# Clearing the accumulators on ScalarE and splitting the expert weights on VectorE instead of GpSimd

## The chip, the core and the metric

The kernel runs on one core of a Trainium2 chip. The metric is the device time of one execution in microseconds (us). The core has five engines with instruction queues of their own: TensorE (PE, matrix products), VectorE (DVE), ScalarE (ACT), GpSimd (POOL) and SyncE (SP, which here issues DMA). They run side by side and meet only through semaphores.

## The reference

One layer of a graph network over 6250 nodes of 256 features and 100,000 edges (`src`, `dst`): a normalisation, a gated graph convolution and a linear attention that are added, and then a mixture of 8 experts of which each node uses 2.

```python
xn = layernorm(x)
# graph part: means over the edges in both directions, then a gated update
input_in  = segment_mean((xn @ W_in.T  + b_in)[src],  dst)
input_out = segment_mean((xn @ W_out.T + b_out)[dst], src)
gi = concat(input_in, input_out) @ W_ih.T + b_ih;  gh = xn @ W_hh.T + b_hh
r, i = sigmoid(gi_r + gh_r), sigmoid(gi_i + gh_i);  n = tanh(gi_n + r * gh_n)
x = x + (1 - i) * xn + i * n + linear_attention(xn)
# expert part
xf = layernorm(x);  idx = top_2(xf @ Wg + bg)
h = gelu(einsum(xf, W1) + b1);  y = einsum(h, W2) + b2       # 8 experts
x = x + sum of y over the two experts of idx
```

## The kernel before

Nodes are taken in 49 blocks of 128 (`NBLK`). The program is a row of blocks of code; at the end of each all engines meet. In the order of time they are: `constants`, `normalise` and `weights` (0 to 183 us), `aggregate` and `last_gather` (183 us to the middle of the span), `update`, `route` (to 3147), `sort_tokens` (3147.8 to 3252), `experts` (to 3690) and `combine`.

`aggregate` sums the rows of neighbours. The edges are sorted by target block in four chunks (two per direction) and every sort has the same steps: `begin` unpacks the edge numbers (in the first sort L1086 and L1087, once the three edge loads are in), `count` and `merge` alternate between VectorE, which makes masks (L541) and writes positions (L609), and TensorE; between them come the `bases`, small steps on VectorE; `spread` writes one-hot matrices (L630, L637; one third of L637's share is made by ScalarE, L1051 and L1055, which waits for the slots of this sort); `fold` ends with the row numbers `other` (L807) and raises `decoded`. Then GpSimd fetches the rows by indirect DMA (L964, two per unit of 256 edges), TensorE sums them with one-hot matrices, and VectorE adds the sums to the accumulators `acc` (L987), 2 x 49 x 258 columns in every partition. While it does so it sorts the next chunk. The first sort has nothing beside it. `acc` has to be zero before the first L987; that is what the semaphore `cleared` stands for. Both clears are GpSimd's in the kernel before.

`sort_tokens` sorts the 12,500 pairs of node and expert by expert, in the same steps with smaller tiles (names `x_`, 98 columns): counts, bases (L565 to L598), eight merges, slots (L616 to L620), a spread of 98 columns in 14 groups of 7, and then L1720 to L1733, which make `tokens` and `home`, the row numbers with which `experts` gathers and scatters. Beside it the expert weights are loaded and split in a high and a low part, since the products are made in a reduced form of float32 three times: SyncE loads 16 pieces of 128x1024 (`raw`, 512 KB, L1651), ScalarE writes the high part (L1661), and GpSimd subtracts it from the raw piece, which gives the low part (L1666). `raw` has four buffers (`RAWS`): the load of piece n waits until the low part of piece n − 4 is made (`wlo`). In `experts` ScalarE copies the first indices from `tokens` (L1830), and GpSimd gathers.

Of the kernel before, what the change touches and what calls it, by code (L numbers as in the profile page):

```python
# [18 lines left out]
F32 = mybir.dt.float32  # L19
# [8 lines left out]
P = 128  # L28
NODES = 6250
D = 256  # L30
NBLK = -(-NODES // P)
# [6 lines left out]
NEXP = 8  # L38
# [25 lines left out]
ACOLS = D + 2  # L64
# [5 lines left out]
RAWS = 4  # L70
# [74 lines left out]
def pairs(n, eng, body, first=0):  # L145

    m = (n - first) // 2
    if m:
        with eng.Fori(0, m) as j:
            for k in range(2):  # L150
                body(j * 2 + (first + k), k)
    if (n - first) % 2:
        body(n - 1, 0)


def cycle(n, m, eng, body, first=0):

    rounds = (n - first) // m
    with eng.Fori(0, rounds) as j:
        for k in range(m):  # L160
            body(j * m + (first + k), k)
    for b in range(first + rounds * m, n):
        body(b, b % m)


def normalise(nc, A, T, V, s):

    ctx = ExitStack()
    with ctx:
# [56 lines left out]
        def _(dve):  # L226
# [22 lines left out]
            def low(b, k):  # L249
                dve.wait_ge(hi_ok, b + 1)  # L250
                nc.vector.tensor_tensor(xlo[:, k, :], XN[:, bass.ds(b, 1), :].rearrange("p o f -> p (o f)"),
                                        xhi[:, k, 0:D].bitcast(F32), ALU.subtract).then_inc(lo_ok, 1)
            cycle(NBLK, SLOTS, dve, low)

            dve.wait_ge(mm, 1)
# [751 lines left out]
def aggregate(nc, A, T, G, acc, s):  # L1007
# [5 lines left out]
    with ctx:  # L1013
# [8 lines left out]
        off_ok, ends_in, cleared = s("g_off"), s("g_ends"), s("g_cleared")  # L1022

        @block.sync
        def _(sp):
            dst, src = (a.rearrange("(p c) -> p c", p=EP) for a in (A.dst, A.src))
            sp.dma_start(ends[0:EP, :], dst).then_inc(ends_in, 16)
            for t, h in ((R.slot_i, 0), (R.tile_i, 1)):
                sp.dma_start(t[0:EP, :], src[:, h * CC:(h + 1) * CC]).then_inc(ends_in, 16)

            for ch in range(NCH - 1):
                G.relay(nc, sp, ch)

        @block.gpsimd
        def _(pool):
            half = NBLK * ACOLS
            nc.gpsimd.memset(acc[:, 0:half], 0.0).then_inc(cleared, 1)
            nc.gpsimd.memset(acc[:, half:], 0.0).then_inc(cleared, 1)
            for ch in range(NCH - 1):
                G.gathers(nc, pool, A, ch)  # L1040

        @block.scalar
        def _(act):
            act.wait_ge(cleared, 3)

            act.wait_ge(R.slots_ok, 1)
            off = G.apart[0:EP, :, :, :].rearrange("p a b c -> p (a b c)")[:, 0:ETILES]
            with act.Fori(0, len(range(ACT_SLOT, CC, R_RING))) as i:
                g = i * R_RING + ACT_SLOT
                act.wait_ge(R.helpers[ACT_SLOT], i * R_RING + R_RING)  # L1050
                nc.scalar.activation(off, T.ramp16[0:EP, 0:ETILES], ACT.Square, bias=R.col[0:EP, bass.ds(g, 1)],  # L1051
                                     scale=-1.0).then_inc(off_ok, 1)
                act.wait_ge(off_ok, i + 1)
                act.wait_ge(R.hot_used, g + 1)
                nc.scalar.activation(R.to_tile[0:EP, ACT_SLOT, 0, :], off, ACT.Relu, bias=one[0:EP, :],  # L1055
                                     scale=-1.0).then_inc(R.helpers[ACT_SLOT], R_RING)
            act.wait_ge(R.helpers[ACT_SLOT], len(range(ACT_SLOT, CC, R_RING)) * R_RING + R_RING)
            act.wait_ge(decoded, 1)

            for ch in range(NCH - 1):  # L1060
                if ch:
                    act.wait_ge(decoded, ch + 1)
                with act.Fori(ch * ROUNDS, (ch + 1) * ROUNDS) as i:
                    for q in range(RING):
                        G.one_hot(nc, act, T, ch, i * RING + q, q)
# [558 lines left out]
class ExpertWeights:  # L1624
# [35 lines left out]
            act.wait_ge(self.raw_in[n % RAWS], 16 * (n // RAWS + 1))  # L1660
            nc.scalar.copy(self.part(n, 0), self.raw[:, n % RAWS, :]).then_inc(self.whi, 1)  # L1661

    def low(self, nc, pool):
        for n in range(2 * NEXP):
            pool.wait_ge(self.whi, n + 1)
            nc.gpsimd.tensor_tensor(self.part(n, 1), self.raw[:, n % RAWS, :], self.part(n, 0).bitcast(F32),  # L1666
                                    ALU.subtract).then_inc(self.wlo, 1)


def sort_tokens(nc, A, T, E, s):  # L1670

    ctx = ExitStack()
    with ctx:
        def sb(name, shape, dt=F32):
            return ctx.enter_context(nc.sbuf_tensor(name, shape, dt))
        token = sb("token", [P, 2 * NBLK], I32)
        high = sb("high", [P, 2 * NBLK], I32)
        low_part = sb("low_part", [P, XTILES])
        flat = sb("flat", [P, XTILES])
        spare = sb("spare", [P, XTILES], I32)  # L1680
        PERX = 7
        R = Sort(nc, ctx, s, "x", P, 2 * NBLK, NEXP, XTILES, NEXP, NEXP, PERX, 2 * NBLK // PERX, together=XPAIR)
        E.buffers(nc, ctx)
        block = ctx.enter_context(nc.Block())
        tok_ok = s("x_tok")

        @block.sync
        def _(sp):
            E.load(sp, A)

        @block.scalar
        def _(act):
            E.high(nc, act)

        @block.gpsimd
        def _(pool):
            nc.gpsimd.iota(token[:, :], pattern=[[P, 2 * NBLK]], base=1, channel_multiplier=1).then_inc(tok_ok, 1)
            nc.gpsimd.iota(spare[:, :], pattern=[[P, XTILES]], base=NBLK * P + 1, channel_multiplier=1).then_inc(tok_ok, 1)
            E.low(nc, pool)

        @block.vector
        def _(dve):
            c = T.dve_chain
            sort = SortDVE(nc, dve, T, R)
            nc.vector.memset(T.tokens[:, XTILES:], 0)
            c.after(dve, nc.vector.tensor_copy(R.key[:, :], T.expert[:, :]))
            cycle(NEXP, MASKS, dve, lambda b, k: sort.count(0, b, k))

            dve.wait_ge(tok_ok, 2)
            c.after(dve, nc.vector.tensor_scalar(high[:, :], token[:, :], LOW, None, ALU.arith_shift_right))  # L1710
            c.after(dve, nc.vector.tensor_copy(R.part1, high[:, :]))
            c.after(dve, nc.vector.tensor_scalar(token[:, :], token[:, :], (1 << LOW) - 1, None, ALU.bitwise_and))
            c.after(dve, nc.vector.tensor_copy(R.part0, token[:, :]))
            for j in range(4):
                sort.bases(0, j, T.xtable[0:1, 0:XTILES], 0)
            cycle(NEXP, MASKS, dve, lambda b, k: sort.merge(0, b, k))
            sort.slots(0)
            pairs(R.n_group, dve, lambda g, k: sort.spread(0, g, PERX, k))
            dve.wait_ge(R.done, 1)
            c.after(dve, nc.vector.tensor_copy(low_part[:, :], R.pp[0][:, 0:XTILES]))  # L1720
            c.after(dve, nc.vector.scalar_tensor_tensor(out=flat[:, :], in0=R.pp[1][:, 0:XTILES],
                                                        scalar=float(1 << LOW), in1=low_part[:, :],
                                                        op0=ALU.mult, op1=ALU.add))

            c.after(dve, nc.vector.tensor_scalar(low_part[:, :], flat[:, :], float(NBLK * P), -float(NBLK * P),
                                                 ALU.is_gt, ALU.mult))
            c.after(dve, nc.vector.tensor_tensor(flat[:, :], flat[:, :], low_part[:, :], ALU.add))
            c.after(dve, nc.vector.tensor_scalar(T.tokens[:, 0:XTILES], flat[:, :], 1.0, 0.0, ALU.subtract, ALU.max))

            c.after(dve, nc.vector.tensor_copy(low_part[:, :], spare[:, :]))  # L1730
            c.after(dve, nc.vector.scalar_tensor_tensor(out=low_part[:, :], in0=flat[:, :], scalar=0.0, in1=low_part[:, :],
                                                        op0=ALU.is_equal, op1=ALU.mult))
            c.after(dve, nc.vector.scalar_tensor_tensor(out=T.home[:, 0:XTILES], in0=flat[:, :], scalar=1.0,  # L1733
                                                        in1=low_part[:, :], op0=ALU.subtract, op1=ALU.add))

        @block.tensor
        def _(pe):
            sort = SortPE(nc, pe, T, R)
            sort.open_count()
            cycle(NEXP, MASKS, pe, lambda b, k: sort.count(0, b, k))  # L1740
            for j in range(4):
                sort.bases(0, j)
            cycle(NEXP, MASKS, pe, lambda b, k: sort.merge(0, b, k))
            sort.open_spread(0)
            pairs(R.n_group, pe, lambda g, k: sort.spread(0, g, PERX, k))
            sort.close_spread()
# [316 lines left out]
```

## Time and profile before

| | |
|---|---|
| runs of the kernel before | 3709.35 us median of 3 (3706.73 to 3711.0) |
| the profiled execution | 3699.48 us, span of its instructions 3697.5 us |
| busy share: TensorE, VectorE, GpSimd, ScalarE | 77%, 67%, 55%, 49% |
| mean granted TensorE clock | 0.887 of full |
| DMA | 579.2 MB, mean 157 GB/s |

The profile is of one execution. A row of the order of time has the start, the time taken, the engine, the line and the operation with what it writes and reads; several like instructions in a row are merged (x5), and their time is then that of all. In brackets stands how long the engine was idle before it and what ended that. The duration of an instruction holds what it waited for inside the engine.

### The profile page before, as it was taken

What the parts mean: (1) busy time and instruction counts of PE and PEld (TensorE: products, weight loads), DVE (VectorE), ACT (ScalarE), POOL (GpSimd) and SP (SyncE); (2) the same over time, 40 slices, a digit from 0 to 9 for tenths busy, and PEclk for the clock granted to TensorE, in tenths of its full rate; (3) what the DMA queues carried; (4) which work ended last, traced back from release to release, by engine and by line L of the source; (5) the groups of instructions that cost most, each with busy time, mean ns of one, the idle gap of its engine ahead of it and who ended that gap; (6) DMA issues with size and microseconds to landing.
All of it is one profiled execution on the core that took longest, in us unless ns stands there. A gap on an engine that the chain in (4) does not pass through costs nothing. (4 is left out here: it accounts for less than half of the span.)

```text
span 3697.5 us, 81282 instructions
## 1 busy us (share of the span) xinstructions
PE 2845.6 (77%) x14287; PEld 1809.9 (49%) x14288; DVE 2487.3 (67%) x6521; ACT 1794.1 (49%) x4092; POOL 2031.4 (55%) x1999
## 2 busy tenths in 40 slices
PE   3558987888867888867888867777769998279984
PEld 3312224444444444444444445556547777179884
DVE  5379997899857899857899943333427774954442
ACT  1105864555554555554555555555553332156662
POOL 1020005677765677775677767666663330458884
PEclk9769998999968999968999968888959996589997
DMA  6100005677765677775677768888874552334445
GB/s 212 41 9 0 0 15 155 177 201 201 199 192 145 175 201 200 200 193 144 177 201 201 199 176 255 270 276 274 276 225 153 168 170 96 103 58 74 74 73 110
DMA packets 219151, 579.20 MB, mean 157 GB/s; under 512 B 36485, under 2 KB 80211, under 8 KB 218448
## 3 DMA queue, kind: packets, MB, share of 16 engines
q0 software_dynamic: 148192, 446.07, 45.6%
q1 hardware_dynamic: 56496, 90.64, 7.5%
q10 hardware_dynamic: 14400, 41.79, 3.0%
q8 instruction: 23, 0.38, 0.0%
q14 instruction: 40, 0.33, 0.0%
HBM read 512.21 MB, written 72.51 MB: 158 GB/s over the span
## 5 line engine op out<-in xcount | busy, mean ns | idle before, releaser
L964 POOL DMA_INDIRECT rows<-split_rows,other x1568 | 1528.3, 975 | 1021.9 <-issue 406.8
L972 ACT ACTIVATE apart<-ramp,minus 128x128 f32<-128x128 f32 x1952 | 677.2, 394 | 943.7 <-PE gps L1002 916.7
L1000 PE MATMUL gps<-rows,hot 128*128 x1952 | 677.2, 362 | 431.3 <-SPq L948 159.2
L712 PE MATMUL e_pp<-e_to_tile,e_to_slot 125*128 125x488 f16 x3200 | 842.9, 376 | 24.7 <-DVE e_to_tile L637 11.3
L987 DVE TENSOR_TENSOR acc<-acc,gps 128x258 f32 x976 | 411.1, 421 | 588.5 <-PE gps L1002 563.5
L1000 PEld LDWEIGHTS gps<-rows,hot 128*128 128x128 f32 x1952 | 410.0, 210 | 791.5 <-issue 786.3
L630 DVE SCALAR_TENSOR_TENSOR e_to_slot<-ramp,e_colsum,e_parts 125x256 f16<-125x256 f16 x1600 | 749.2, 475 | 2.9 <-DVE e_before L620 2.2
L1002 PE MATMUL gps<-rows,hot 128*128 x1952 | 580.0, 311 | 0.0
L637 DVE TENSOR_SCALAR e_to_tile<-ramp,e_before 125x488 f16<-125x488 f16 x1467 | 518.8, 354 | 0.0
L976 ACT ACTIVATE hot<-apart,g_one 128x256 fp32r<-128x256 f32 x976 | 496.3, 509 | 31.6
L712 PEld LDWEIGHTS e_pp<-e_to_tile,e_to_slot 125*128 125x128 f16 x3200 | 214.9, 98 | 418.7 <-DVE e_to_tile L637 278.8
L1002 PEld LDWEIGHTS gps<-rows,hot 128*128 128x128 f32 x1952 | 417.1, 214 | 5.0
L1821 POOL DMA_INDIRECT x_rows<-y,xhome x112 | 204.1, 1822 | 64.7 <-issue 35.3
L609 DVE COPY_PREDICATED e_pos<-e_mask,e_pp 125x400 f32<-125x400 uint16 x224 | 135.6, 606 | 51.7 <-PE e_pp L697 40.9
L1807 POOL DMA_INDIRECT xrows<-x_rows,xidx x112 | 114.5, 1022 | 96.7 <-ACT xidx L1830 62.9
L1051 ACT ACTIVATE apart<-ramp,e_before 125x488 f32<-125x488 f16 x133 | 93.4, 702 | 150.1 <-DVEq L621 132.3
L541 DVE TENSOR_SCALAR e_mask<-e_key,ramp 125x400 f16<-125x400 f16 x452 | 137.7, 325 | 23.3 <-PE e_pa L660 17.5
L1889 DVE TENSOR_TENSOR y<-epy,b 128x256 f32<-128x256 f32 x112 | 42.2, 419 | 165.0 <-DMA x_rows<-y,xhome 164.1
L1486 PE MATMUL upo<-whi,thi 128*128 128x512 f32 (+1 forms) x392 | 143.0, 365 | 0.0
L1384 POOL TENSOR_TENSOR uxn<-uparts 128x256 f32<-128x256 f32 x49 | 34.6, 705 | 194.0 <-DMA ux<-in_x_dram 193.9
L1916 PE MATMUL eph<-xth,w1h_st 128*128 128x256 f32 x448 | 132.6, 296 | 0.0
L1488 PE MATMUL upo<-whi,tlo 128*128 128x512 f32 (+1 forms) x392 | 132.2, 337 | 0.0
(347 smaller groups left out, 4591.3 us busy)
## 6 DMA issues: line engine op xcount, KB each, us to landing
rows<-split_rows,other POOLq DMA_INDIRECT x1568
pre_rows<-bpre ACTq DMA_DIRECT2D x49, 512.0 KB, 4.6
upre<-pre_rows SPq DMA_DIRECT2D x49, 512.0 KB, 3.7
split_rows<-both SPq DMA_DIRECT2D x49, 257.0 KB, 3.2
bparts<-split_rows ACTq DMA_DIRECT2D x49, 257.0 KB, 6.5
uparts<-split_rows SPq DMA_DIRECT2D x49, 257.0 KB, 3.7
raw<-in_w_dram SPq DMA_DIRECT2D x16, 512.0 KB, 4.4
x_rows<-acc SPq DMA_DIRECT2D x49, 128.0 KB, 1.7
```

Source lines behind the costliest of these rows:

```text
L541: return self.nc.vector.tensor_scalar(R.mask[0:n, k, :], R.key[0:n, :], self.T.ramp32[0:n, bass.ds(b, 1)], None, ALU.is_equal).then_inc(R. ...
L630: last = nc.vector.scalar_tensor_tensor(out=R.to_slot[0:m, k, j, :, :], in0=T.ramp16[0:m, 0:P].unsqueeze(1).to_broadcast([m, 2, P]), scala ...
L637: last = nc.vector.tensor_scalar(R.to_tile[0:m, k, j, :], T.ramp16[0:m, 0:R.tiles], R.col[0:m, e], None, ALU.is_equal)
L712: last = self.nc.tensor.matmul(R.pp[q][:, 0:R.tiles], R.to_slot[0:m, k, j, q, :], R.to_tile[0:m, k, j, :], start=False, stop=False)
L964: nc.gpsimd.indirect_dma_start(out=self.rows[:, at:at + SPLIT].bitcast(F32), out_offset=None, in_=A.split_dram[:, :], in_offset=bass.Indir ...
L972: last = nc.scalar.activation(self.apart[:, q % 2, g, :], T.ramp32[:, :], ACT.Square, bias=self.minus[:, ch % 2, bass.ds(t, 1)])
L976: nc.scalar.activation(self.hot[:, q % 2, :, :], self.apart[:, q % 2, :, :], ACT.Relu, bias=self.one[:, :], scale=-1.0).then_inc(self.hot_ ...
L987: nc.vector.tensor_tensor(a, a, self.ps[:, q % 2, 0:ACOLS], ALU.add).then_inc(self.added, 1)
L1000: nc.tensor.matmul(self.ps[:, q % 2, 0:ACOLS], w, self.rows[:, bass.ds(at + g * SPLIT, ACOLS)], start=g == 0, stop=False)
L1002: last = nc.tensor.matmul(self.ps[:, q % 2, 0:D], w, self.rows[:, bass.ds(at + (g * SPLIT + ACOLS), D)], start=False, stop=g == UNIT - 1)
L1486: nc.tensor.matmul(out, thi[:, k, q, :], part(W.hi, o, q), start=False, stop=False)
L1821: nc.gpsimd.indirect_dma_start(out=A.x1_dram[:, :], out_offset=bass.IndirectOffsetOnAxis(ap=home_st[:, q, g:g + 1], axis=0), in_=y[:, q % ...
```

## The change

Two pieces of work leave GpSimd. The two memsets of `acc` are now two copies on ScalarE, which read a tile of zeros that is broadcast over the 49 blocks; ScalarE issues them first in `aggregate`, before it waits. The low parts of the expert weights are now made by VectorE, in its own queue between the steps of the sort of tokens: pieces 0 to 3 behind the bases, 4 to 7 behind the slots, 8 to 15 behind the spread. Loads and high parts stay as they were, with the same four buffers. From here on lines of the changed kernel stand one to four higher than those of the kernel before.

```diff
@@ aggregate
         @block.gpsimd
         def _(pool):
-            half = NBLK * ACOLS
-            nc.gpsimd.memset(acc[:, 0:half], 0.0).then_inc(cleared, 1)
-            nc.gpsimd.memset(acc[:, half:], 0.0).then_inc(cleared, 1)
             for ch in range(NCH - 1):
                 G.gathers(nc, pool, A, ch)
 
         @block.scalar
         def _(act):
+            rows = acc[:, :].rearrange("p (b c) -> p b c", c=ACOLS)
+            for h in range(2):
+                nc.scalar.copy(rows[:, h * NBLK:(h + 1) * NBLK, :],
+                               T.zeros16[:, 0:ACOLS].unsqueeze(1).to_broadcast([P, NBLK, ACOLS])).then_inc(cleared, 1)
             act.wait_ge(cleared, 3)
@@ ExpertWeights
-    def low(self, nc, pool):
-        for n in range(2 * NEXP):
-            pool.wait_ge(self.whi, n + 1)
-            nc.gpsimd.tensor_tensor(self.part(n, 1), self.raw[:, n % RAWS, :], self.part(n, 0).bitcast(F32),
+    def low(self, nc, dve, n0, n1):
+        for n in range(n0, n1):
+            dve.wait_ge(self.whi, n + 1)
+            nc.vector.tensor_tensor(self.part(n, 1), self.raw[:, n % RAWS, :], self.part(n, 0).bitcast(F32),
                                     ALU.subtract).then_inc(self.wlo, 1)
@@ sort_tokens
         def _(pool):
...
-            E.low(nc, pool)
 
         @block.vector
         def _(dve):
...
             for j in range(4):
                 sort.bases(0, j, T.xtable[0:1, 0:XTILES], 0)
+            E.low(nc, dve, 0, RAWS)
             cycle(NEXP, MASKS, dve, lambda b, k: sort.merge(0, b, k))
             sort.slots(0)
+            E.low(nc, dve, RAWS, 2 * RAWS)
             pairs(R.n_group, dve, lambda g, k: sort.spread(0, g, PERX, k))
+            E.low(nc, dve, 2 * RAWS, 2 * NEXP)
             dve.wait_ge(R.done, 1)
```

What GpSimd has in its queue where `aggregate` begins, before (−) and now; the gathers wait for the first sort:

```order
 L169 UNCONDITIONAL_BRANCH
 L1034 UNCONDITIONAL_BRANCH
-L1037 MEMSET acc 128x12642
-L1038 MEMSET acc 128x12642
 L964 DMA rows<-split_rows,other 128x514 x1176
```

Both memsets are gone, and nothing else in that queue moved. ScalarE's queue of the changed kernel at the same place, from the last of `weights` to the first of its share of the first spread:

```order
L368 ACTIVATE whi<-WF 128x1024 x5
L336 UNCONDITIONAL_BRANCH
L1039 UNCONDITIONAL_BRANCH
L1043 CAST acc<-zeros 128x12642 x2
L1049 UNCONDITIONAL_BRANCH
L1049 ISA
L1052 ISA
L1052 ACTIVATE apart<-ramp,e_before 125x488
```

The two copies stand ahead of everything that ScalarE does in `aggregate`, and they are the only rows added. VectorE's queue of the changed kernel in the sort of tokens, from the end of the slots to the first one-hot matrices of the spread:

```order
L619 TENSOR_SCALAR x_tile_i<-x_slot_i 128x98
L620 CAST x_before<-x_tile_i 128x98
L1667 TENSOR_TENSOR w1l<-raw,w1h 128x1024
L1667 TENSOR_TENSOR w2l<-raw,w2h 128x1024
L1667 TENSOR_TENSOR w1l<-raw,w1h 128x1024
L1667 TENSOR_TENSOR w2l<-raw,w2h 128x1024
L149 UNCONDITIONAL_BRANCH
L149 ISA
L630 ISA
L630 SCALAR_TENSOR_TENSOR x_to_slot<-ramp,x_colsum,x_parts 128x256
```

The four rows L1667 are new between L620 and L149; the same four stand behind L598, ahead of the merges, and eight behind the last row of the spread, ahead of the copy of `low_part`.

## Rows read from the trace of the kernel before

**Rows 1.** The page, busy time of each engine, share and instructions.
```profile
PE 2845.6 (77%) x14287; PEld 1809.9 (49%) x14288; DVE 2487.3 (67%) x6521; ACT 1794.1 (49%) x4092; POOL 2031.4 (55%) x1999
```

**Rows 2.** By stretch: length, busy PE, PEld, DVE, ACT, POOL, clock, DMA share, GB/s.
```profile
183.00:205.00 22.00, 0.49 (x1) 0.10 (x1) 12.93 (x4) 0.00 (x0) 21.20 (x2) 0.50 0.11 37
...
250.00:546.00 296.00, 264.67 (x986) 68.67 (x986) 280.67 (x797) 186.70 (x266) 0.13 (x1) 0.98 0.00 0
3152.00:3190.00 38.00, 4.66 (x28) 2.18 (x27) 35.78 (x34) 16.60 (x16) 37.01 (x16) 0.50 0.71 225
```

**Rows 3.** Order of time, start of the first sort.
```profile
183.21 10.63 POOL L1037 MEMSET acc<- 128x12642 f32 x1 [140.24 <-POOLq L336]
...
192.48 12.15 DVE L1086 TENSOR_SCALAR e_slot_i<-e_slot_i 125x400 int32<-125x400 int32 x1 [8.69 <-DMA e_tile_i<-in_src_dram]
193.78 10.63 POOL L1038 MEMSET acc<- 128x12642 f32 x1
...
205.28 0.37 DVE L1086 TENSOR_SCALAR e_tile_i<-e_tile_i 125x400 int32<-125x400 int32 x1
```

**Rows 4.** Order of time, first work of ScalarE and GpSimd behind the sort.
```profile
307.65 0.70 ACT L1051 ACTIVATE apart<-ramp,e_before 125x488 f32<-125x488 f16 x1 [132.25 <-DVEq L621]
...
545.87 1.04 POOL L964 DMA_INDIRECT rows<-split_rows,other  x1 [341.45 <-DVE other L807]
```

**Rows 5.** Order of time, sort of tokens, bases and merges.
```profile
3147.81 1.97 SPq L1651 DMA_DIRECT2D raw<-in_w_dram  x4
...
3154.44 1.15 DVE L568 TENSOR_TENSOR_SCAN x_before<-x_colsum,x_slot_i 128x98 f32<-128x98 f32 x1
...
3155.62 0.15 DVE L573 TENSOR_SCALAR x_total_i<-x_before 128x1 int32<-128x1 f32 x1
...
3162.35 2.39 POOL L1666 TENSOR_TENSOR w1l<-raw,w1h 128x1024 fp32r<-128x1024 f32 x1
3162.54 2.27 DVE L592 TENSOR_SCALAR x_tile_i<-x_slot_i 128x98 int32<-128x98 int32 x1
...
3173.95 0.25 DVE L598 TENSOR_SCALAR xtable<-x_pt 1x112 int32<-1x112 f32 x1
...
3190.25 0.25 DVE L609 COPY_PREDICATED x_pos<-x_mask,x_pp 128x98 f32<-128x98 uint16 x1
```

**Rows 6.** Order of time, sort of tokens, last merge to first indices.
```profile
3191.15 0.27 DVE L609 COPY_PREDICATED x_pos<-x_mask,x_pp 128x98 f32<-128x98 uint16 x1 [0.49 <-PE x_pp L697]
3191.45 0.21 DVE L616 CAST x_slot_i<-x_pos 128x98 int32<-128x98 f32 x1
3191.70 0.21 DVE L617 TENSOR_SCALAR x_tile_i<-x_slot_i 128x98 int32<-128x98 int32 x1
...
3249.32 0.27 DVE L1720 COPY low_part<-x_pp 128x112 f32<-128x112 f32 x1 [1.77 <-PE x_pp L651]
...
3252.09 0.20 ACT L1830 COPY xidx<-tokens 128x8 int32<-128x8 int32 x1 [64.29 <-PEq L1673]
```

**Rows 7.** VectorE's five subtractions (order of time); raw: landing, high parts (by tile).
```profile
177.20 5.75 DVE L420 TENSOR_TENSOR wlo<-WF,whi 128x1024 fp32r<-128x1024 f32 x5
...
DMA to landing us min/median/max: 4.0/4.4/7.1
...
L1661 ACT CAST w1h<-raw x8: 1044/1046/1047, 3151.9 to 3183.2; 128x1024 fp32r<-128x1024 f32 x8
```

**Rows 8.** Order of time, first sort: turn through TensorE, merge steps.
```profile
242.10 0.17 DVE L734 CAST e_cut<-e_cut_i 128x2 f16<-128x2 int32 x1
...
242.78 0.16 DVE L740 COPY e_firsts<-e_pa 128x3 f32<-128x3 f32 x1
...
249.78 0.60 DVE L609 COPY_PREDICATED e_pos<-e_mask,e_pp 125x400 f32<-125x400 uint16 x1
...
254.89 0.60 DVE L609 COPY_PREDICATED e_pos<-e_mask,e_pp 125x400 f32<-125x400 uint16 x1 [0.19 <-PE e_pp L697]
```

**Rows 9.** Table by stretch, columns as in rows 2: gathers and updates.
```profile
560.00:3000.00 2440.00, 1937.45 (x8972) 1184.42 (x8973) 1700.06 (x4640) 1266.87 (x3133) 1603.21 (x1674) 0.90 0.70 201
```

## The prediction

> **What bounds the kernel now.** Start with the busy times of the page [rows 1]. No engine is busy for more than 77% of the span, so no share of busy time says what an edit is worth; the two stages that the diff touches have to be read by themselves. The table by stretch [rows 2] shows them. In 183–205 us GpSimd is busy for 21.2 of 22.0 us, and VectorE shows 12.9 us for four instructions. In 3152–3190 us VectorE (35.8 us) and GpSimd (37.0 us) are both nearly full, while VectorE runs only 34 instructions, about 1 us each. TensorE does almost nothing in either, so VectorE's chain sets their length.
>
> The order of time says why. In the first stage [rows 3] VectorE starts L1086, an integer shift of 125x400, at 192.48 and shows it for 12.15 us. The same line on the other half takes 0.37 us at 205.28. The first ends at 204.63, just after GpSimd's second clear, which started at 193.78 and took 10.63 us. So VectorE did not compute for 12 us: it was held by GpSimd's two clears. This stands on the path, since everybody waits for the first sort: ScalarE 132.3 us, to 307.65, and GpSimd's gathers 341.5 us, to 545.87, until VectorE's `other` (L807) is written [rows 4].
>
> In the second stage [rows 5] the same shows in small. L592, 98 columns, takes 2.27 us and ends at 3164.81, when the GpSimd subtraction (L1666) that started at 3162.35 has ended. 16 such subtractions stand in a row there [rows 2]. Once they are over, an instruction of the same form takes 0.21 us (L616, L617 [rows 6]). The one-element instructions (L573, 0.15 us) were not held. The path behind it: the sort's spread, then L1720 to L1728 make `tokens`, from which ScalarE, idle for 64.3 us, copies the first indices at 3252.09 [rows 6]. All experts' work follows.
>
> **The change, part by part.** *Clears taken from GpSimd.* L1086 starts when the last edge load has landed, which the clears don't touch in the order, and takes 0.37 us instead of 12.15: **11.8 us gained**. ScalarE gets two copies of 128x12642. None is in the trace; the nearest are its copies of 128x1024, 1.05 us each [rows 7]: 1.02 ns per column, so up to 12.9 us each, done by 209. From below, nothing is faster than the 10.6 us of GpSimd's own clear; from above, 20 us each would end at 223. ScalarE is then idle until 307.65 [rows 4], some 296 after the change, and VectorE asks for the cleared accumulators only at the sort's end. Costs nothing; the cover is 90 us.
>
> Here a rule of the Trainium skill can be weighed (SBUF — State Buffer, section "Who interferes with whom"): whoever issues first holds the port pair that VectorE and GpSimd share "for the whole instruction" and the other blocks. The row agrees that the other blocks, but L1086 came during the first clear, which ended at 193.84, and also sat through the second. By the rule's single instruction the gain here would be 1.4 us, by the row it is 11.8.
>
> Could more come back, because the edge loads land sooner? VectorE sat idle 8.69 us for them [rows 3]. Bound below: nothing. Bound above: a 512 KB weight load lands 4.0 us after issue at best [rows 7], so some 4 us. Taken: 0, since nothing but coincidence in time ties the loads to the clears.
>
> Against it: TensorE runs nearly at its full clock, 0.98, in 250–546 [rows 2], after a stretch at the lower level, 0.50, in 183–205 [rows 2]. The first merge steps are still slow: L609 starts at 249.78 and, four steps on, at 254.89, 1.28 us apart [rows 8]. If the rise stays where it is while the work moves forward 11.8 us, 9 more steps run so; the fastest pair of such steps that stands here is 0.90 apart [rows 5, 6], so at most 9 x 0.38 = 3.4 us are lost. If the rise moves along, nothing. I take 0.
>
> *Low parts taken from GpSimd.* Three pieces.
>
> (a) Bases, from L568 to the end of L598: 3154.44 to 3174.20 = 19.8 us. Unheld: the scan lies between the 0.21 of another 98-column instruction and the 1.15 that it shows held, and I put it near the lower, at 0.36; three one-element steps at 0.19 apart; 0.68 for the turn through TensorE (L734 to L740 in the edge sort, [rows 8]); then two small steps at 0.19 and seven of 98 to 112 columns at 0.25, as L616 to L617 stand unheld [rows 6]; about 0.25 for L598 and 0.1 around. Sum 4.1 us. Gained 15.7.
>
> (b) Merges, to the end of L609 at 3191.42: 17.2 us. The unheld pair stands 0.90 us apart (3190.25 to 3191.15, [rows 5, 6]), eight make 7.2. Gained 10.0. Together (a) and (b) give 25.7 us.
>
> (c) Added to VectorE: 16 subtractions of 128x1024. The same form took 5.75 us for five in a row (L420), 1.15 each [rows 7]; GpSimd's 2.38 is the far bound and not this engine's. Twelve of them lie on the path in full, four before the merges, four before the spread, four behind it: 12 x 1.15 = 13.8 us. The first eight don't wait: loads 0 to 3 leave from 3147.8 on, as the stage starts [rows 5], land at most 7.1 us later and are converted in 1.05 us each [rows 7], while the bases end at 3158.5; loads 4 to 7 are issued by 3163 as the first four low parts free their buffers, and are wanted near 3172. The last four do wait. Their buffers come free only as parts 8 to 11 are made behind the spread, so load 15 is issued at their end, lands 4.0 to 7.1 us later (median 4.4) [rows 7], is converted in 1.05 us and subtracted in 1.15. With four in flight I take 5.0, so 7.35 us with 0.15 for semaphores. Behind the spread VectorE sat idle 1.77 us until L1720 (at 3249.32, [rows 6]), which it covers: net 5.6. Behind these waits on VectorE stand L1720 to L1728, and for them the whole expert stage waits.
>
> Sum of the stage: 25.7 − 13.8 − 5.6 = **6.3 us gained** (7.3 with 4.0 us landings, 4.2 with 7.1).
>
> *Total*: 11.8 + 6.3 = 18.1 us. The profiled execution took 3699.5 us (span 3697.5), so it would become 3681.4. The median of the runs is 3709.35, 9.9 above that execution; the same gain gives **3691 us**.
>
> **The rivals.**
> - *More than that*: the edge loads also land up to 4 us sooner, and the shifted work meets a better clock in the gathers: 3681 to 3686 us. A page says against the first half: the Trainium skill (SBUF — State Buffer, "Who interferes with whom") has it that DMA never contends with a compute engine, which would leave the loads where they are and the sum as it is. Chance 0.08.
> - *Only the clears pay*: the low parts on VectorE take back what the freed GpSimd gives. This needs the tail behind the spread to be 6 us longer than 7.4, or the bases not to shrink since another thing held them. For: VectorE becomes the only worker of the stage, and the last four loads stand in the open. Against: the holds end exactly with GpSimd's instructions. 3698 us. Chance 0.12.
> - *The change does not do what it says*: ScalarE's long copies hold VectorE as GpSimd's did, so L1086 stays long, and the second stage nets little. In 3152–3190 ScalarE's 1.05 us copies leave no mark on VectorE's one-element steps, against it. About 3709 minus 0 to 7. Chance 0.08.
> - *Slower*: the gathers and updates in 560–3000 us, where TensorE is busy 1937 us at a granted clock of 0.90 [rows 9], meet a lower clock because they start 12 us earlier in their pattern. One point of the clock there is worth 1937 x 0.01/0.90 = 21.5 us if all of it is on the path. To end slower than before by 0.2%, it must cost 18.1 + 7.4 = 25.5 us, so from 1.2 points on; at 1.5 points it costs 32 us and the time is 3723. For: the mean of 0.90 stands between two levels, 0.5 and 1, so the clock changes many times in this stage. Against: three runs agree within 4.3 us. Chance 0.04.
>
> **How the numbers follow.** The forecast itself has 0.68; its own range is 3685 (loads 4 us sooner and short landings, with a little margin) to 3698 (clock rise left behind 3.4, long landings 2.1, and the 2 us by which runs differ). The whole range, 3681 to 3701, takes in "more" and "only the clears" and leaves out most of the last two. About 0.2%, 7.4 us, is what a measurement can tell from no change: faster means under 3701.9. Forecast, "more" and nearly all of "only the clears" make faster 0.87; same is 0.09; slower 0.04.
>
> **What would show it.** In the changed profile: L1086 at 0.4 us twice, and GpSimd's first gather near 534 instead of 545.9. ScalarE's two clears ending before 210. In the sort of tokens no VectorE instruction of 98 columns over 0.4 us; subtractions in a row at three places, four, four and eight, of which the last four wait for ScalarE; from the stage's start at 3147.8 to L1830 about 98 us instead of 104.3. Wrong would be: L1086 still long, landings over 10 us in the tail, VectorE's subtractions well over 1.2 us, or a gather stage of another length than before.

## The result and the profile after

| | before | changed |
|---|---|---|
| median of the runs of this comparison | 3708.04 us (3693.25 to 3711.0, 4 runs) | 3672.95 us (3669.5 to 3679.63, 4 runs) |
| the profiled execution | 3699.48 us, span 3697.5 | 3679.63 us, span 3677.8 |
| mean granted clock | 0.887 | 0.891 |

The ratio is 0.9913, with a 95% interval of 0.9893 to 0.9933: the changed kernel is 25 to 40 us faster. Forecast were 18.1 us, and the range ended at 3681, so the time lies outside it. The two profiled executions, though, stand 19.8 us apart, close to the forecast: that of before lies 8.6 us below its median, that of the changed kernel 6.7 above. So part of the miss may lie in how a single profile stands to the median. The busy times after answer to [rows 1]: VectorE has fallen by 23 us although it got 16 instructions more, since its time held no waits of that kind any more.

```profile
PE 2842.5 (77%) x14287; PEld 1807.3 (49%) x14288; DVE 2464.2 (67%) x6537; ACT 1815.9 (49%) x4094; POOL 1973.4 (54%) x1981
```

The order of time of the changed kernel at the start of the first sort, beside [rows 3], and GpSimd's first gather, beside [rows 4]:

```profile
183.34 21.36 ACT L1043 CAST acc<-zeros 128x12642 f32<-128x12642 f16 x2 [7.83 <-PEq L336]
...
192.49 0.37 DVE L1087 TENSOR_SCALAR e_slot_i<-e_slot_i 125x400 int32<-125x400 int32 x1 [8.59 <-DMA e_tile_i<-in_src_dram]
...
193.51 0.37 DVE L1087 TENSOR_SCALAR e_tile_i<-e_tile_i 125x400 int32<-125x400 int32 x1
```
```profile
535.10 1.05 POOL L964 DMA_INDIRECT rows<-split_rows,other  x1 [492.10 <-DVE other L807]
```

The shift that stood at 12.15 us takes 0.37, beside two ScalarE copies that run through it. The copies take 10.7 us each, to 204.70. The edge loads have landed as late as before (8.59 us of idle time, 8.69 before). The first gather comes 10.8 us sooner, not 11.8. The first masks of the sort (L541) start at 211.03 before and at 199.28 now, 11.8 us sooner; behind them the sort took 334.8 us before and 335.8 now. The windows of 225 to 250 us tell why, here of the changed kernel (length, PE, PEld, DVE, ACT, POOL, clock, DMA share, GB/s):

```profile
225.00:250.00 25.00, 14.65 (x48) 6.64 (x48) 18.44 (x56) 0.00 (x0) 0.00 (x0) 0.61 0.00 0
```

and of the kernel before:

```profile
225.00:250.00 25.00, 16.39 (x40) 4.24 (x39) 17.69 (x59) 0.00 (x0) 0.00 (x0) 0.50 0.00 0
```

In both the clock stands at 0.50 (1.2 GHz) first. In the changed kernel it rises within the window, near 244.5 us (0.55 in 240 to 245, 1.00 in 245 to 250); before, it rises behind it, near 254.7 (0.53 in 250 to 255, 1.00 in 255 to 260). So the rise has moved forward by 10 us and the work by 11.8, and some merge steps more are slow. The change isn't the reason for this last 1 us: from the first masks to the first gather it took 334.8 to 335.9 us in the eight profiles of this document with the clears on GpSimd, and 334.4 to 335.9 in the seven with the clears on ScalarE and no other edit of the first sort. In two later profiles of the changed kernel the window of 225 to 250 had a mean of 0.71, and the gathers began at 531.7 and 531.9.

The sort of tokens of the changed kernel, which starts at 3136.05, beside [rows 5] and [rows 6]:

```profile
3142.72 0.36 DVE L568 TENSOR_TENSOR_SCAN x_before<-x_colsum,x_slot_i 128x98 f32<-128x98 f32 x1
...
3145.04 0.21 DVE L592 TENSOR_SCALAR x_tile_i<-x_slot_i 128x98 int32<-128x98 int32 x1
...
3146.07 0.25 DVE L598 TENSOR_SCALAR xtable<-x_pt 1x112 int32<-1x112 f32 x1
3146.35 1.23 DVE L1667 TENSOR_TENSOR w1l<-raw,w1h 128x1024 fp32r<-128x1024 f32 x1
...
3156.44 0.27 DVE L609 COPY_PREDICATED x_pos<-x_mask,x_pp 128x98 f32<-128x98 uint16 x1 [0.29 <-PE x_pp L697]
...
3161.51 1.22 DVE L1667 TENSOR_TENSOR w2l<-raw,w2h 128x1024 fp32r<-128x1024 f32 x1
3162.64 0.47 DVE L630 SCALAR_TENSOR_TENSOR x_to_slot<-ramp,x_colsum,x_parts 128x256 f16<-128x256 f16 x1
```

The bases, from L568 to the end of L598, take 3.6 us. The first four subtractions stand 1.14 us apart and wait for nothing; the end of the last L609 is at 3156.71, which leaves 3156.71 − 3146.32 − 4 x 1.14 = 5.8 us for the merges. Behind the spread:

```profile
3223.01 1.23 DVE L1667 TENSOR_TENSOR w1l<-raw,w1h 128x1024 fp32r<-128x1024 f32 x1 [1.43 <-ACT w1h L1662]
3225.28 1.22 DVE L1667 TENSOR_TENSOR w2l<-raw,w2h 128x1024 fp32r<-128x1024 f32 x1 [1.05 <-ACT w2h L1662]
3226.55 1.23 DVE L1667 TENSOR_TENSOR w1l<-raw,w1h 128x1024 fp32r<-128x1024 f32 x1
3227.87 1.23 DVE L1667 TENSOR_TENSOR w2l<-raw,w2h 128x1024 fp32r<-128x1024 f32 x1
3229.01 0.27 DVE L1723 COPY low_part<-x_pp 128x112 f32<-128x112 f32 x1
```
```profile
3231.78 0.20 ACT L1833 COPY xidx<-tokens 128x8 int32<-128x8 int32 x1 [3.94 <-PEq L1674]
```

The first of the last eight starts at 3216.95, so the tail is 12.06 us, with two short waits for ScalarE and its loads. From the stage's start to the first indices it takes 95.7 us instead of 104.3. The long stage between shows no worse clock, 0.91 for 0.90 (compare [rows 9]):

```profile
560.00:3000.00 2440.00, 1934.62 (x8988) 1185.21 (x8988) 1699.40 (x4628) 1266.56 (x3129) 1599.05 (x1672) 0.91 0.70 201
```

### The profile page after: what moved, and what is told of

Its sections match the earlier page's. It is cut to its first block and busy times, and to the rows that moved or that the text cites. A ratio compares the mean times of both kernels' runs of the same rounds, so it can differ in the third digit from the quotient of the medians.

```text
span 3677.8 us, 81283 instructions
## 1 busy us (share of the span) xinstructions
PE 2842.5 (77%) x14287; PEld 1807.3 (49%) x14288; DVE 2464.2 (67%) x6537; ACT 1815.9 (49%) x4094; POOL 1973.4 (54%) x1981
## 5 line engine op out<-in xcount | busy, mean ns | idle before, releaser
L637 DVE TENSOR_SCALAR e_to_tile<-ramp,e_before 125x488 f16<-125x488 f16 x1467 | 515.8, 352 | 0.0
L609 DVE COPY_PREDICATED e_pos<-e_mask,e_pp 125x400 f32<-125x400 uint16 x224 | 135.6, 606 | 51.3 <-PE e_pp L697 40.6
L541 DVE TENSOR_SCALAR e_mask<-e_key,ramp 125x400 f16<-125x400 f16 x452 | 136.9, 323 | 23.9 <-PE e_pa L660 18.3
```

The costliest lines, as they stand in the source:

```text
L637: last = nc.vector.tensor_scalar(R.to_tile[0:m, k, j, :], T.ramp16[0:m, 0:R.tiles], R.col[0:m, e], None, ALU.is_equal)
```

## The experiments

Four lengths are read from each profile: the start of the first gather; from there to the start of the sort of tokens (the gathers); from there to the first indices (the sort of tokens); from there to the end of the span (the experts). They are gathered in a table behind the last experiment.

**The changed kernel again, and its halves.** First the changed kernel unchanged, then each part of the change alone. Against the changed kernel, "clears only" puts the subtractions back on GpSimd, in a row:

```diff
-            E.low(nc, dve, 0, RAWS)
-            E.low(nc, dve, RAWS, 2 * RAWS)
-            E.low(nc, dve, 2 * RAWS, 2 * NEXP)
+            E.low(nc, pool)
```

and "lows only" puts the memsets back (`half` as before; the lines of the copies are cut short here):

```diff
-                nc.scalar.copy(rows[:, h * NBLK:(h + 1) * NBLK, :], ...).then_inc(cleared, 1)
+            nc.gpsimd.memset(acc[:, 0:half], 0.0).then_inc(cleared, 1)
+            nc.gpsimd.memset(acc[:, half:], 0.0).then_inc(cleared, 1)
```

> The changed kernel once more, beside the kernel before, for a comparison with more pairs. Theory A (the two stages account for all: the first sort 11.8 us shorter less about 1, the sort of tokens 8.5 us shorter, nothing else; the 32 us between the medians came from which executions were drawn): ratio 0.9945, 20 us. Theory B (the rest of the program, moved 11 us earlier, meets a better granted clock in the gathers and gives some 12 us more in most executions): ratio near 0.991, 32 us, with the clock of its runs above that of the runs before.

Measured: 3676.58 us (3670.1 to 3692.11, 6 runs) against 3709.42 us (15 runs), ratio 0.9927 (0.9907 to 0.9947). The larger gain is there in a second comparison too. The interval takes in the ratios of both theories, 0.9945 and 0.991.

> Only the clears move to ScalarE; the low parts of the expert weights stay on GpSimd. Theory A: 10.8 to 11.8 us faster, ratio 0.997; the sort of tokens as before, about 104 us from its first load to the first indices. Theory B: some 23 us faster, ratio 0.994, since it is the shift of the gathers that brings the clock.

Measured: 3692.65 us (10 runs), ratio 0.9957 (0.9945 to 0.997): theory A's 0.997 stands at the edge of the interval, theory B's 0.994 just outside. The sort of tokens wasn't as before. Its trace has, in the sort of tokens, one VectorE instruction that is held for 30 us,

```profile
3148.06 30.12 DVE L591 TENSOR_SCALAR x_slot_i<-x_before,x_base 128x98 int32<-128x98 f32 x1
3178.21 0.21 DVE L592 TENSOR_SCALAR x_tile_i<-x_slot_i 128x98 int32<-128x98 int32 x1
```

and beside it GpSimd's subtractions in a row, of which these are the one that ran when it started and the last:

```profile
3145.69 2.40 POOL L1667 TENSOR_TENSOR w1l<-raw,w1h 128x1024 fp32r<-128x1024 f32 x1
...
3175.73 2.37 POOL L1667 TENSOR_TENSOR w2l<-raw,w2h 128x1024 fp32r<-128x1024 f32 x1
```

VectorE gets its turn once the last subtraction has ended, at 3178.10. In the first profile of before, VectorE had slipped in an instruction between each two subtractions. So the same code can be held in two ways, and the stage took 110.5 us here where the forecast was made on 104.3.

> Only the low parts move to VectorE; GpSimd clears the accumulators as before. Theory A and theory B both: 8.5 us faster, ratio 0.9977, since nothing ahead of 3147 us moves; if the gain is 20 us here, the clock theory in the gathers falls. The held integer shift (12.15 us) must be there again.

Measured: 3688.51 us (6 runs), ratio 0.9953 (0.9939 to 0.9968). The 0.9977 that both theories gave is outside: this half gains more than the 8.5 us of the first pair of profiles. The hold at the start of the first sort is back, in full:

```profile
190.85 12.33 DVE L1086 TENSOR_SCALAR e_slot_i<-e_slot_i 125x400 int32<-125x400 int32 x1 [8.51 <-DMA e_tile_i<-in_src_dram]
```

Both halves pay. Their ratios multiply to 0.9910, and both together gave 0.9927 (0.9907 to 0.9947) in the same comparison. So the gain has two sources, and that one takes from the other isn't shown.

**The last eight low parts inside the spread.** The spread is cut behind its groups 4 and 8, and four subtractions stand at each cut, so that the last loads need not wait for its end.

```diff
-            pairs(R.n_group, dve, lambda g, k: sort.spread(0, g, PERX, k))
-            E.low(nc, dve, 2 * RAWS, 2 * NEXP)
+            pairs(4, dve, spread)
+            E.low(nc, dve, 2 * RAWS, 3 * RAWS)
+            pairs(8, dve, spread, first=4)
+            E.low(nc, dve, 3 * RAWS, 4 * RAWS)
+            pairs(R.n_group, dve, spread, first=8)
```

> The changed kernel with the last eight low parts put inside the spread (four behind 4 of its 14 groups, four behind 8) instead of behind it. If the tail of waits behind the spread is what the last four loads cost, it goes: the time from the spread's last instruction to the copy of low_part falls back to 1.8 us, and with four subtractions of 1.14 us added to the spread the stage is about 6 us shorter than in the changed kernel (ratio to before 0.993 by theory A). Rival: the loads in the middle of the spread land late too, and the wait only moves: no change against the changed kernel.

Measured: 3681.85 us (6 runs), ratio 0.9929 (0.9914 to 0.9944): no gain over the changed kernel, and the stage takes 94.4 us for 95.6. The 6 us that were expected aren't there. The wait behind the spread is back as it was before the change:

```profile
3232.27 0.28 DVE L1727 COPY low_part<-x_pp 128x112 f32<-128x112 f32 x1 [1.77 <-PE x_pp L651]
```

The tail of 12.06 us is replaced by these 1.77 us and by eight subtractions at 1.14: 10.9 us. Moving work within VectorE's queue doesn't take it off the path. Only VectorE's waits can be saved there, 12.06 − 8 x 1.14 = 2.9 us (the two long ones are 1.43 and 1.05), of which the wait for TensorE takes 1.77 back.

**The kernel before, three times more.** No edit; the question is how the holds differ from execution to execution.

> The kernel before, unchanged, profiled once more. In one profile of it VectorE slipped in between GpSimd's back-to-back subtractions (holds of 2.3 us each, stage 104.3 us); with only the clears moved, VectorE's L591 was held once for 30.1 us through 13 of them (stage 110.5 us). Theory C (which of the two happens is drawn in each execution, and the first profile of before drew the cheap one): over three looks at least one has a hold of 20 us or more in the sort of tokens, with a stage of 110 us. Rival: the kernel before always slips in, 104.3 us every time, and the 12 us missing between forecast and medians lie in the gathers. The other hold, 12.15 us behind the two clears, is there in every look by both.

> Second look at the kernel before. Theory C: stage of 104.3 or of about 110 us, drawn anew. Rival: 104.3 again.

> Third look at the kernel before. Theory C: stage of 104.3 or of about 110 us, drawn anew. Rival: 104.3 again.

Measured: 3710.78, 3711.15 and 3705.63 us. In each, VectorE first slips in between subtractions as before, mostly 2.2 to 2.4 us at a time, and then one instruction is held longer. The first:

```profile
3179.02 2.23 DVE L541 TENSOR_SCALAR x_mask<-x_key,ramp 128x98 f16<-128x98 f16 x1
3181.33 11.54 DVE L541 TENSOR_SCALAR x_mask<-x_key,ramp 128x98 f16<-128x98 f16 x1
```

the second:

```profile
3180.76 15.69 DVE L541 TENSOR_SCALAR x_mask<-x_key,ramp 128x98 f16<-128x98 f16 x1 [0.35 <-DVE xtable L598]
```

the third:

```profile
3187.11 6.90 DVE L541 TENSOR_SCALAR x_mask<-x_key,ramp 128x98 f16<-128x98 f16 x1
```

and GpSimd's last subtraction in the first of them, which ends at 3192.82, as that hold does (3192.87):

```profile
3190.45 2.37 POOL L1666 TENSOR_TENSOR w2l<-raw,w2h 128x1024 fp32r<-128x1024 f32 x1
```

All three long holds end with the row, and where they begin differs between executions of one program. The stage took 107.1, 108.4 and 105.4 us. So the rival, 104.3 us every time, is out; theory C was right in kind, but no hold reached its 20 us and no stage its 110. None of the four executions of the kernel before repeats another in this stage, and the one on which the forecast rests was the cheapest.

At the clears the executions differ too. Five of the seven profiles with the two memsets show one hold of 11.96 to 12.33 us. In the third look, and in the second one of "lows only" further down (there 1.70 and 10.15 us), VectorE came in between the memsets and was then held by the second:

```profile
194.03 1.71 DVE L1086 TENSOR_SCALAR e_slot_i<-e_slot_i 125x400 int32<-125x400 int32 x1 [8.56 <-DMA e_tile_i<-in_src_dram]
...
196.39 10.15 DVE L1086 TENSOR_SCALAR e_tile_i<-e_tile_i 125x400 int32<-125x400 int32 x1
```

The first masks came 27.0 us behind the block's first instruction on VectorE, for 27.8 with one long hold, and 15.5 to 16.0 with the clears on ScalarE. The price is nearly the same either way.

**The clears in 14 pieces on GpSimd.** The kernel before, with its two memsets cut into 14 of 1806 columns:

```diff
-            nc.gpsimd.memset(acc[:, 0:half], 0.0).then_inc(cleared, 1)
-            nc.gpsimd.memset(acc[:, half:], 0.0).then_inc(cleared, 1)
+            for k in range(14):
+                last = nc.gpsimd.memset(acc[:, k * half // 7:(k + 1) * half // 7], 0.0)
+            last.then_inc(cleared, 2)
```

> The kernel before with GpSimd's two clears of 12642 columns cut in 14 of 1806, back to back. If a hold lasts for one GpSimd instruction, the first integer shift is held for under 1.7 us and the next ones for as much, in steps. If it lasts until GpSimd's queue of such instructions has a pause, it is held for about 12 us as before, through 7 or more of the pieces. By theory C a mixture can come too: some instructions slip in, one is held long.

Measured: 3699.3 us in one run, which says nothing by itself, since runs of the kernel before spread over 30 us; the gathers begin at 545.3. VectorE:

```profile
193.15 1.51 DVE L1087 TENSOR_SCALAR e_slot_i<-e_slot_i 125x400 int32<-125x400 int32 x1 [9.00 <-DMA e_tile_i<-in_src_dram]
194.70 0.58 DVE L1088 TENSOR_TENSOR ends<-ends,e_slot_i 125x400 int32<-125x400 int32 x1
195.31 1.12 DVE L1087 TENSOR_SCALAR e_tile_i<-e_tile_i 125x400 int32<-125x400 int32 x1
...
198.23 1.73 DVE L1093 TENSOR_SCALAR e_before<-ends 125x400 int32<-125x400 int32 x1
...
205.27 1.75 DVE L1100 CAST e_parts<-e_slot_i 125x400 f16<-125x400 int32 x1
207.06 0.37 DVE L1101 TENSOR_SCALAR e_slot_i<-e_colsum 125x400 int32<-125x400 int32 x1
```

and GpSimd's row:

```profile
183.58 23.20 POOL L1038 MEMSET acc<- 128x1806 f32 x14 [140.60 <-POOLq L336]
```

Here each instruction with one input waits for a piece of the clear (1.1 to 1.75 us) instead of one waiting for the whole, and none is held through the pieces behind it, the first of the three expectations. The holds end with the row of memsets, at 206.8. A line with two inputs, L1088, is not held: 0.58 us, as in the changed kernel. The first masks come at 209.4, 25.7 us behind the block's first instruction on VectorE: of the 12 us between the two kernels, eight short holds instead of one long give back 2. What counts most is the end of GpSimd's row. In the sort of tokens of the same execution one L541 was held for 15.78 us, and the stage took 108.6.

**Two buffers instead of four.** The kernel before, with gaps between GpSimd's subtractions, since each then waits for a load:

```diff
-RAWS = 4
+RAWS = 2
```

> The kernel before with two raw buffers instead of four: GpSimd's subtractions can no longer stand back to back, since each pair waits for loads of 4 us and more and a high part. Theory C (a VectorE instruction is held until GpSimd's row of instructions has a gap, and slipping in between two is luck): no hold over about 4.8 us, the first sort unchanged with its 12 us hold, and the sort of tokens shorter than before although GpSimd ends much later, near 100 us; ratio 0.998. Rival (each hold costs the same per subtraction, 16 of them whatever the gaps): the stage stays at 104 to 108 us, and the time too.

Measured: 3708.48 us (12 runs) against 3703.68 us (19 runs), ratio 1.0005 (0.9992 to 1.0017). GpSimd now idles before most subtractions:

```profile
3173.38 2.40 POOL L1666 TENSOR_TENSOR w1l<-raw,w1h 128x1024 fp32r<-128x1024 f32 x1 [2.04 <-ACT w1h L1661]
3177.36 2.34 POOL L1666 TENSOR_TENSOR w2l<-raw,w2h 128x1024 fp32r<-128x1024 f32 x1 [1.58 <-ACT w2h L1661]
```

and VectorE is held once by nearly each, never over 2.42 us:

```profile
3173.58 2.24 DVE L541 TENSOR_SCALAR x_mask<-x_key,ramp 128x98 f16<-128x98 f16 x1
...
3177.48 2.29 DVE L616 CAST x_slot_i<-x_pos 128x98 int32<-128x98 f32 x1
...
3188.07 2.42 DVE L637 TENSOR_SCALAR x_to_tile<-ramp,x_before 128x112 f16<-128x112 f16 x1
```

The stage takes 107.0 us, near the mean of 107.4 of the six executions with the subtractions in a row. So no hold is long once there are gaps, as theory C had it, but the price is the rival's: the gaps only carry the holds on into the spread (L637). Of what was tried, only taking the subtractions off GpSimd made the stage shorter.

**The changed kernel and the low parts alone, once more on another chip.** The edits are those above.

> The changed kernel a third time, beside the next run. By the stages of the profiles so far it differs from the kernel with only the low parts moved by the first sort alone, 11.1 us. If moving the gathers 11 us earlier also brings a better clock there, by more: 15 us or over.

Measured: 3673.15 us (6 runs), ratio 0.9925 (0.9904 to 0.9946).

> Only the low parts on VectorE, a second time. Against the kernel before: the sort of tokens falls from a mean of 107.4 us (six profiles with GpSimd's subtractions: 104.3 to 110.5) to 95.6 us, 11.8 us, ratio 0.9968, not the 8.5 us of the first profile; first sort and gathers as before. If the ratio is near 0.9953 again, some 5 us more come from a place that no stage shows.

Measured: 3692.48 us (7 runs), ratio 0.9961 (0.9948 to 0.9974), which takes in 0.9968 as well as the 0.9953 of the first time. Between "lows only" and the whole change lie 19.3 us here by the medians, over the 15 that were to point to a better clock. By the means of the runs it is 15.3 us, and 12.2 in the first set, each give or take 7. The clears' 11.9 us of the table below are within both.

**Does it matter when the gathers begin?** Of the gain, some did not seem to be in the two sorts. The changed kernel with 26 memsets on VectorE ahead of the first L1087 starts its gathers as late as the kernel before; it was run twice, and between them the changed kernel as it is.

```diff
+                        for _ in range(26):
+                            c.after(dve, nc.vector.memset(R.before[:, :], 0.0))
```

> The changed kernel with 26 memsets of 0.4 us put on VectorE ahead of the first integer shift, so that the first sort and all behind it start about 11 us later, as in the kernel before. Theory D (the place in time of the gathers sets their clock): from the first gather to the sort of tokens about 2604 us, and 15 to 17 us slower than the changed kernel. Theory E (that stretch is drawn anew in each execution, whatever comes before it): about 2598 us on the mean, 11 us slower than the changed kernel.

> The changed kernel beside the delayed one. Both theories: near 3674 us; the stretch of the gathers about 2598 us by D, 2598 to 2604 by E.

> The delayed kernel a second time, for a second profile and twice the runs; as for the first.

> The changed kernel a second time in this comparison, for a second profile and twice the runs; as for the first.

Measured, against 3701.78 us of before (22 runs, 3690.52 to 3720.55): delayed 3687.05 and 3692.46 us (11 and 12 runs; ratios 0.9963 and 0.9969), as it is 3683.83 and 3678.11 us (6 and 6 runs; ratios 0.9946, interval 0.9928 to 0.9964, and 0.9941, interval 0.9926 to 0.9957). The trace shows the delay longer than the 11 us aimed at: the memsets start at 191.86, here is the last row of them, and L1087 (L1089 there) comes at 205.83, 14.0 us later. Theory D would then give some 18 to 20 us, theory E 14.

```profile
204.86 0.93 DVE L1086 MEMSET e_before<- 128x400 f32 x2
205.83 0.37 DVE L1089 TENSOR_SCALAR e_slot_i<-e_slot_i 125x400 int32<-125x400 int32 x1
```

By the means of the runs the delay costs 3689.57 − 3678.85 = 10.7 us (give or take 4): no more than its own length, and less than theory D asks for. The gathers of the delayed profiles took 2594.0 and 2602.4 us, of the others of the changed kernel 2591.5 to 2605.6. So starting the gathers sooner brings the shift, and nothing on top of it is seen.

**All profiles.** Means in us, with the range and the number of profiles:

| | GpSimd | moved by the change | difference |
|---|---|---|---|
| first gather, by who clears | 546.3 (544.6 to 547.7, 8) | 533.8 (531.7 to 536.2, 7) | 12.5 |
| from the first VectorE instruction of `aggregate` to the first gather, by who clears | 362.84 (361.6 to 363.6, 8) | 350.99 (350.2 to 351.9, 7) | 11.9 |
| gathers, by who clears | 2604.4 (2597.3 to 2607.7, 8) | 2598.3 (2591.5 to 2605.6, 7) | 6.1 |
| of them with TensorE at its lower level (1.2 GHz), by who clears | 539.7 (512 to 556, 8) | 517.3 (500 to 530, 7) | 22.3 |
| sort of tokens, by who subtracts | 107.4 (104.3 to 110.5, 6) | 95.7 (95.4 to 96.2, 9) | 11.7 |
| experts, by who subtracts | 447.3 (445.4 to 451.4, 7) | 446.3 (444.2 to 448.3, 10) | 1.0 |

The delayed kernels are not in the first four rows, two buffers and the subtractions inside the spread not in the row of the sort of tokens. The length of the gathers goes with the time at the lower level: over all 17 profiles, the delayed ones with 515 and 531 us among them, the correlation is 0.84. Such a correlation doesn't say why the clock differs. Over all comparisons the kernel before took 3705.0 us in the mean (65 runs, 3690.5 to 3720.6) and the changed one 3677.3 (28 runs, 3665.1 to 3692.1): 27.7 us.

## Why the prediction was wrong

The mechanism was right in both places. The step that failed is the sum for the sort of tokens, "6.3 us gained": it measured 8.6 us in the first pair of profiles and 11.7 in the mean of all. Beside it the rest of the program was taken as unchanged, and the range was too narrow.

- *Clears*, 11.8 us. Right: L1086 fell to 0.37, ScalarE's copies ended at 204.70 (taken: by 209) and held nobody, the loads did not land sooner. Counted from the start of the block the first gather came 11.9 us sooner over all profiles. From the start of the span it was 12.5, of which 0.6 us is that of the blocks ahead, whose end varied by nearly 4 us (the first VectorE instruction of `aggregate` started at 181.2 to 185.0). The first pair showed 10.8 because of where the clock's rise fell in either execution.
- *(a) Bases*, 4.1 us unheld, measured 3.6; *(b) merges*, 7.2 us, measured 5.8. Together 1.9 us more gained. The 0.90 us step was one pair, whose first L609 started (3190.25) as GpSimd's last subtraction ended (3190.28); in the changed kernel the eight L609 start 0.52 to 1.01 us apart, 0.77 in the mean.
- *(c) Added work*: 12 subtractions at 1.15 us and a tail of 7.35, together with four of the twelve 11.95 us; measured 1.14 and 12.06. Right.
- *The price of the holds before.* "Gained 15.7" and "Gained 10.0" were read from one execution and carried over to the median. How VectorE is held differs between executions, and that one was the cheapest of those profiled: 104.3 us for the stage, 107.4 in the mean of six. This is 3.1 of the 5.4 us by which the stage's gain was put too low, (a) and (b) are 1.9, and 0.4 isn't placed. The text put the same gain on the profiled execution and on the median, 9.9 us above it, as if that distance lay elsewhere. In part it did: that profile is 7.9 us shorter than the means of the table, of which 3.1 are in the sort of tokens, 2.5 in the gathers, 1.9 in the experts and 0.4 ahead of the gathers.
- *The rest of the program*, taken as unchanged. The experts' 1.0 us isn't told from nothing, as they vary by 6 us under the same code. The gathers are 6.1 us shorter in the mean, with 22 us less at the lower level of the clock. An earlier start isn't the reason, as the delayed kernel shows. Whether taking the clears off GpSimd has a part in it, or the seven profiles drew better than the eight, stays open: the kernel with 14 memsets on GpSimd had 2597.3 us with 512 at the lower level, and one profile of the changed kernel 2605.6 with 527.
- *Total.* The two sorts hold 12.5 + 11.7 = 24.2 us of the 27.7 between the means of all runs. Taken from 3709.35, these give 3685 and 3682 us, both inside the range. The first comparison gave more, 35 us by its medians and 31.3 (give or take 9) by its means, with four runs on each side. So that the time fell outside the range is also the draw of these runs, which no term of the sum could have given.
- *The range.* It took 2 us for how runs differ, after three runs within 4.3 us. Later runs of the kernel before spread over 30 us, and comparisons of the changed kernel gave 18 to 35 us of gain by their medians.
- *Rivals.* "More than that" had the right side. Its loads did not land sooner; a better clock in the gathers is there in the mean, but not by the shift from which it was argued. "Only the clears pay" fell (low parts alone: ratios 0.9953 and 0.9961). "Does not do what it says" fell with the copies that held nobody. "Slower" fell too: the clock in 560 to 3000 us was 0.91 for 0.90.

The rule weighed in the prediction, of the Trainium skill (SBUF — State Buffer, "Who interferes with whom"), that the pair is held "for the whole instruction", is too mild for some of these executions: 30.12 us through a row of instructions of 2.4 us each, and 12.15 us through a second memset. Others keep to it: 1.71 us to the end of the first memset, then 10.15 us by the second. Even these have no gain of 1.4 us, which the prediction read from the rule: it counted the first memset alone, but the next VectorE instruction with one input met the second. By the masks (27.0 us against 15.9 in the mean), one instruction at a time makes the gain 11.1 us. What the same section says of DMA agrees: idle time before L1086 8.69 us, after 8.59.

## What to carry to other kernels

Where a small VectorE instruction shows ten times its usual duration, look at what GpSimd runs at that time: the price is not one GpSimd instruction but up to all that is left of its row, and moving the row to ScalarE, or even to VectorE itself at 1.14 us for 2.31, gives it back. Gaps in the row, or shorter pieces, gave back none or 2 of 12 us here. Such a price can differ between executions of one program (104.3 to 110.5 us for one stage here), so read it from several profiles, and ask how the profiled execution stands to the median before its stretches are taken for the kernel's.

## What the runs showed of the hardware that was not expected

- A VectorE instruction is either let in between two GpSimd instructions that stand back to back, or it can stay out until the end of their row: 6.90, 11.54, 15.69, 15.78 and 30.12 us in five executions of the sort of tokens, with none in a sixth. At the two memsets it stayed out for 11.96 to 12.33 us in five profiles and was let in once in two. What decides it is not shown.
- It depends on the instruction. With memsets on the other side, VectorE's instructions with one input were held (1.1 to 1.75 us), the one with two inputs was not (0.58 us). Beside the subtractions, which read two tiles, one with two inputs was held too (L579, 1.61 us, 0.25 in the changed kernel), and one-element instructions were not (L573, 0.15 us in both).
- ScalarE writes the 128x12642 accumulators from a broadcast zero tile in 10.7 us each, as GpSimd's memset does in 10.6, and the VectorE instructions beside it took their usual 0.37 and 0.57 us.
